# A transformer block on eight cores: second-norm scales by pairs, mixing between the read-out sums, and a bank wait of its own

### Which function is being tuned?

```python
def layernorm(x):                                   # eps 1e-5, gains 1 and offsets 0 in the inputs
    m = mean(x); return (x - m) / sqrt(var(x) + eps)

def ffn(x):                                         # channel mixing
    xp = shift_down_one_row(x)                      # the row before, zero for the first
    xr, xk = mu_r*x + (1-mu_r)*xp, mu_k*x + (1-mu_k)*xp
    return sigmoid(xr @ W_r.T) * (square(relu(xk @ W_k.T)) @ W_v.T)

def delta(x):
    q, k, v = split(x @ gates_w + gates_b); lr = x @ lr_w + lr_b
    k = k / norm(k)
    u = solve_triangular(tril(k @ k.T, -1) + I, v)
    return (q @ k.T) @ (lr * u) @ out_w + out_b     # linear: q @ (k.T @ (lr*u)); no mask

x = x + 0.5 * ffn(layernorm(x))
a = layernorm(x)
a = a + delta(layernorm(a))
a = a + relu(layernorm(a) @ w1 + b1) @ w2 + b2
x = x + a
x = x + 0.5 * ffn(layernorm(x))
```

### What was edited?

In the delta rule, the product of the old state for rows 0 to 127 waits for the state addition that frees its own PSUM tile, and that for rows 128 to 255 for the next one; before, both waited for the last addition. In the second half, the 1/std and offset of the second norm are made for two groups of rows at a time, not for all four; the scaled rows of groups 2 and 3 go to a part of BT that is free by then, not to the two halves of lnb2; the mixing for k does blocks 0 to 3 ahead of the third gate, and blocks 4 to 7 in pairs behind the first and the second residual addition of the next turn; the first three relus of the key sums stand ahead of the first norm's second pair of scales; and the second sigmoid stands behind all four scalings of the second norm. The transposes' order in SyncE's list follows.

```diff
--- before.py
+++ after.py
@@ -855,7 +855,7 @@
                 if m == 0:
                     return
                 if j < 2:
-                    pe.wait_ge(S.c_ga, 8 * m)
+                    pe.wait_ge(S.c_ga, 8 * m - 1 + j)
                 else:
                     pe.wait_ge(S.c_u, 4 * m + j - 1)
                 for ik in range(NCT):
@@ -1425,6 +1425,11 @@
         def v_bank(f, j):
             return (16 * (f + 1) + (5, 11, 13, 15)[j]) % 3
 
+        def ln2(a, j):
+
+
+            return lnb2[:, C * j:C * (j + 1)] if j < 2 else BT[a % 3][:, C * (j - 2):C * (j - 1)]
+
         def pe_b(pe):
             def row_mm(bank, lhs, j, rhs):
                 for h in range(2):
@@ -1598,14 +1603,15 @@
             def bn2(a, j):
                 g = 4 * a + j
                 v.wait_ge(S.b_x2, g + 1)
-                v.wait_ge(S.b_rs2, a)
+                v.wait_ge(S.b_rs2, 2 * a + j // 2 - 1)
                 stats(x1i[:, C * (g % 8):C * (g % 8 + 1)], S.b_bn2, S.b_st2, g, mw)
 
-            def nb_2(a):
-                v.wait_ge(S.b_rs2, a + 1)
-                v.wait_ge(S.b_x2n, 4 * a)
-                v.e.scalar_tensor_tensor(out=nbs[:, 4:8], in0=mw[:, 0:8:2], scalar=-1.0, in1=rss[:, 4:8],
-                                         op0=ALU.mult, op1=ALU.mult).then_inc(S.b_nb2, 1)
+            def nb_2(a, p):
+                lo = 4 + 2 * p
+                v.wait_ge(S.b_rs2, 2 * a + p + 1)
+                v.wait_ge(S.b_x2n, 4 * a + 2 * p - 2)
+                v.e.scalar_tensor_tensor(out=nbs[:, lo:lo + 2], in0=mw[:, 4 * p:4 * p + 4:2], scalar=-1.0,
+                                         in1=rss[:, lo:lo + 2], op0=ALU.mult, op1=ALU.mult).then_inc(S.b_nb2, 1)
 
             def mix_sub(f, k):
                 v.e.tensor_sub(BT[f % 3][:, 512 * k:512 * (k + 1)], ln3T[:, LNP * k + LNO:LNP * k + LNO + 512],
@@ -1663,8 +1669,14 @@
                 if a < NM:
                     a1_add(a, 0)
                     bn1(a, 0)
+                if f >= 0:
+                    mix_k(f, range(4, 6))
+                if a < NM:
                     a1_add(a, 1)
                     bn1(a, 1)
+                if f >= 0:
+                    mix_k(f, range(6, 8))
+                if a < NM:
                     a1_add(a, 2)
                     nb_1(a, 0)
                     bn1(a, 2)
@@ -1700,19 +1712,22 @@
                     o_add(f, 0)
 
                 if a < NM:
-                    for j in range(4):
+                    for j in range(3):
                         x2_add(a, j)
                         bn2(a, j)
-                    nb_2(a)
+                    x2_add(a, 3)
+                    nb_2(a, 0)
+                    bn2(a, 3)
+                    nb_2(a, 1)
 
                 if f >= 0:
                     t3(f, 1)
                     o_add(f, 1)
+                if a < NM:
+                    mix_k(a, range(4))
+                if f >= 0:
                     t3(f, 2)
                     o_add(f, 2)
-                if a < NM:
-                    mix_k(a, range(8))
-                if f >= 0:
                     t3(f, 3)
                     o_add(f, 3)
 
@@ -1757,21 +1772,24 @@
                 a_.e.activation(out=r2_sb[:, C * (j % 2):C * (j % 2 + 1)], in_=ABC[r_bank(f, j)][:, :], func=AF.Sigmoid
                                 ).then_inc(S.b_sig, 1)
 
-            def scales2(a):
-                a_.wait_ge(S.b_st2, 4 * (a + 1))
-                a_.e.activation(out=lgs[:, 4:8], in_=mw[:, 1:8:2], func=AF.Ln, bias=ccols[:, 0:1]).then_inc(S.b_lg2, 1)
-                a_.wait_ge(S.b_lg2, a + 1)
-                a_.wait_ge(S.b_nb2, a)
-                a_.e.activation(out=rss[:, 4:8], in_=lgs[:, 4:8], func=AF.Exp, scale=ccols[:, 1:2]).then_inc(S.b_rs2, 1)
+            def scales2(a, p):
+                n, lo = 2 * a + p, 4 + 2 * p
+                a_.wait_ge(S.b_st2, 4 * a + 2 * p + 2)
+                a_.e.activation(out=lgs[:, lo:lo + 2], in_=mw[:, 4 * p + 1:4 * p + 4:2], func=AF.Ln, bias=ccols[:, 0:1]
+                                ).then_inc(S.b_lg2, 1)
+                a_.wait_ge(S.b_lg2, n + 1)
+                a_.wait_ge(S.b_nb2, n - 1)
+                a_.e.activation(out=rss[:, lo:lo + 2], in_=lgs[:, lo:lo + 2], func=AF.Exp, scale=ccols[:, 1:2]
+                                ).then_inc(S.b_rs2, 1)
 
             def norm2(a, j):
                 g = 4 * a + j
-                a_.wait_ge(S.b_nb2, a + 1)
+                a_.wait_ge(S.b_nb2, 2 * a + j // 2 + 1)
                 if j < 2:
                     a_.wait_ge(A1_T[j % 2], 32 * (a + 1))
                 else:
-                    a_.wait_ge(X2_T[j % 2], 32 * a + 16)
-                a_.e.activation(out=lnb2[:, C * (j % 2):C * (j % 2 + 1)], in_=x1i[:, C * (g % 8):C * (g % 8 + 1)],
+                    a_.wait_ge(S.b_hmm, 8 * (a + 1))
+                a_.e.activation(out=ln2(a, j), in_=x1i[:, C * (g % 8):C * (g % 8 + 1)],
                                 func=AF.Identity, scale=rss[:, 4 + j:5 + j], bias=nbs[:, 4 + j:5 + j]
                                 ).then_inc(S.b_x2n, 1)
 
@@ -1782,19 +1800,20 @@
                     norm1(a, 0)
                     norm1(a, 1)
                 if f >= 0:
-                    k_relu(f, 0)
+                    for dk in range(3):
+                        k_relu(f, dk)
                 if a < NM:
                     scales1(a, 1)
                 if f >= 0:
-                    k_relu(f, 1)
+                    k_relu(f, 3)
                 if a < NM:
                     norm1(a, 2)
                 if f >= 0:
-                    k_relu(f, 2)
+                    k_relu(f, 4)
                 if a < NM:
                     norm1(a, 3)
                 if f >= 0:
-                    for dk in range(3, NCT):
+                    for dk in range(5, NCT):
                         k_relu(f, dk)
                 if a < NM:
                     for dk in range(NCT):
@@ -1802,18 +1821,14 @@
                 if f >= 0:
                     sig(f, 0)
                 if a < NM:
-                    scales2(a)
-                if f >= 0 and a == NM:
-                    sig(f, 1)
-                if a < NM:
+                    scales2(a, 0)
                     norm2(a, 0)
                     norm2(a, 1)
-                if f >= 0 and a < NM:
-                    sig(f, 1)
-                if a < NM:
+                    scales2(a, 1)
                     norm2(a, 2)
                     norm2(a, 3)
                 if f >= 0:
+                    sig(f, 1)
                     sig(f, 2)
                     sig(f, 3)
 
@@ -1837,18 +1852,16 @@
             q.wait_ge(S.c_w, NT)
             load_bt(1)
             q.wait_ge(S.m_mm, NCT)
-            def tr(dst, pitch, off, j, sem):
-                q.e.dma_start(out=kq(dst, pitch)[:, :, off + 128 * j:off + 128 * (j + 1)],
-                              in_=lnb2[:, C * (j % 2):C * (j % 2 + 1)], transpose=True).then_inc(sem[j % 2], 16)
-
             def a1_tr(a, j):
                 q.wait_ge(S.b_a1n, 4 * a + j + 1)
-                tr(BT[a % 3], 512, 0, j, A1_T)
+                q.e.dma_start(out=kq(BT[a % 3], 512)[:, :, 128 * j:128 * (j + 1)],
+                              in_=lnb2[:, C * (j % 2):C * (j % 2 + 1)], transpose=True).then_inc(A1_T[j % 2], 16)
 
             def x2_tr(a, j):
                 q.wait_ge(S.b_x2n, 4 * a + j + 1)
                 q.wait_ge(S.b_carry, a + 1)
-                tr(ln3T, LNP, LNO, j, X2_T)
+                q.e.dma_start(out=kq(ln3T, LNP)[:, :, LNO + 128 * j:LNO + 128 * (j + 1)],
+                              in_=ln2(a, j), transpose=True).then_inc(X2_T[j % 2], 16)
 
             def store(f, j):
                 g = 4 * f + j
@@ -1879,11 +1892,9 @@
                 if a < NM:
                     x2_tr(a, 1)
                     x2_tr(a, 2)
+                    x2_tr(a, 3)
                 if f >= 0:
                     store(f, 1)
-                if a < NM:
-                    x2_tr(a, 3)
-                if f >= 0:
                     next_x1(f, 1)
                     store(f, 2)
                     next_x1(f, 2)
```

### What did one profiled run look like?

One profiled execution on the slowest core, in us unless ns is written; L12 is line 12 of the kernel. 1 busy time (PEld: TensorE's weight loads), 2 busy tenths in 40 slices (PEclk: granted clock), 3 DMA queues, 4 the chain that ended last, 5 costly groups with the idle time before them and its releaser, 6 DMA issues.

```text
span 3514.0 us, 46276 instructions; the slowest of 8 cores (3496.7 to 3514.0 us)
## 1 busy us (share of the span) xinstructions
PE 3215.5 (92%) x16147; PEld 1503.6 (43%) x16466; DVE 2155.5 (61%) x2987; ACT 1295.6 (37%) x1695; POOL 249.6 (7%) x140
## 2 busy tenths in 40 slices
PE   5598988997999999999999987999999999999998
PEld 2243434443544444444444433444444444444443
DVE  4787888853454445444544346666666666666665
ACT  3365565663333333333333113333333333333332
POOL 2316317000000000000000000000000000000000
PEclk9799999998999999999999999999999999999999
DMA  9567768663212111211124732333333333333321
GB/s 203 173 206 210 222 210 230 190 168 112 49 37 61 37 49 37 61 37 49 37 49 84 151 77 45 83 84 83 84 85 84 84 84 84 84 84 84 84 67 59
DMA packets 480739, 351.53 MB, mean 100 GB/s; under 512 B 405376, under 2 KB 405376, under 8 KB 480512
## 3 DMA queue, kind: packets, MB, share of 16 engines
q1 hardware_dynamic: 462496, 306.53, 33.1%
q0 software_dynamic: 16288, 41.95, 5.7%
q10 hardware_dynamic: 1728, 0.08, 0.1%
HBM read 181.78 MB, written 88.08 MB: 77 GB/s over the span
## 4 chain that ended last, share of the span: by engine, by line
PE 66%; DVE 14%; issue 8%; DMA 6%; ACT 5%; SPq 1%; DVEq 0%; ACTq 0%; another core or an unknown queue 0%
PE PX L1439 6%; PE PW L1439 5%; PE PA L1432 4%; PE PTU L1432 4%; PE PB L1432 4%; PE PB L923 3%; PE PA L863 3%; PE PX L775 3%; PE PW L775 3%; DMA ln3T<-lnb 3%; PE PB L863 3%; DVE bnA L1573 3%; PE PA L923 3%; PE PW L287 2%; PE PX L287 2%
## 5 line engine op out<-in xcount | busy, mean ns | idle before, releaser
L287 PE MATMUL PW<-xkT,wk_s 128*128 128x512 bf16 x501 | 125.4, 391 | 53.3 <-DVE xkT L393 26.3
L1173 ACT ACTIVATE S_b<-S_f 128x1024 bf16<-128x1024 f32 x120 | 126.8, 1057 | 120.4 <-DVE S_f L1065 111.6
L1439 PE MATMUL PX<-xkh,wk_s 128*128 128x512 bf16 x508 | 133.7, 409 | 29.5 <-ACT r_sb L1745 29.3
L1439 PE MATMUL PW<-xkh,wk_s 128*128 128x512 bf16 x497 | 129.6, 403 | 33.8 <-ACT r_sb L1745 28.0
L1038 DVE SCALAR_TENSOR_TENSOR nb_Q<-cst,PW 128x512 bf16<-128x512 f32 x96 | 66.0, 687 | 151.9 <-PE PW L828 94.6
L923 PE MATMUL PA<-wt,khat 128*128 128x512 bf16 x482 | 126.7, 379 | 7.0 <-DVE S_f L1065 5.9
L1439 PE MATMUL PW<-bt,w_s 128*128 128x512 bf16 x497 | 121.4, 383 | 11.9 <-DMA bt<-lnb 11.1
L1055 DVE TENSOR_SCALAR wt<-ut,lr_c 128x1024 bf16<-128x1024 bf16 x64 | 31.1, 486 | 163.7 <-ACT ut L1167 163.7
L923 PE MATMUL PB<-wt,khat 128*128 128x512 bf16 x497 | 127.5, 379 | 0.8
L1065 DVE TENSOR_TENSOR S_f<-S_f,PA 128x1024 f32<-128x1024 f32 x56 | 68.1, 1216 | 93.8 <-PE PA L906 93.8
L1158 ACT ACTIVATE nb_MT<-PW 128x512 bf16<-128x512 f32 x96 | 57.2, 595 | 183.2 <-PE PW L839 183.2
(11 more groups left out here) (264 smaller groups left out, 6593.8 us busy)
## 6 DMA issues: line engine op xcount, KB each, us to landing
x0a<-X SPq DMA_DIRECT2D x64, 512.0 KB, 6.0
X1S<-x1b SPq DMA_DIRECT2D x64, 512.0 KB, 3.6
x1i<-X1S SPq DMA_DIRECT2D x64, 512.0 KB, 4.0
OUT<-x1i SPq DMA_DIRECT2D x64, 512.0 KB, 2.7
x0b<-X SPq DMA_DIRECT2D x15, 2048.0 KB, 10.7
A0N<-a0nb SPq DMA_DIRECT2D x64, 256.0 KB, 4.1
xtok<-A0N SPq DMA_DIRECT2D x16, 1024.0 KB, 5.5
pstg<-WG POOLq DMA_DIRECT2D x24, 512.0 KB, 7.1
```

The lines of the kernel that those rows point to most:

```text
L287: i = pe.e.matmul(WX[dk % 2][:, :], wk_s[:, C * ck + 128 * dk:C * ck + 128 * (dk + 1)], XK[m % 2][:, 512 * ck:512 * (ck + 1)], start=(ck = ...
L1173: a.e.activation(out=S_b[:, C * ik:C * (ik + 1)], in_=S_f[:, C * ik:C * (ik + 1)], func=AF.Identity).then_inc(S.c_sb, 1)
L1439: i = pe.e.matmul(bank[:, :], w[:, C * ck + 128 * dk:C * ck + 128 * (dk + 1)], rhs[:, 512 * ck:512 * (ck + 1)], start=(ck == 0), stop=(ck ...
```

### What were the times without the change?

| what | value |
|---|---|
| median of 3 runs | 3540.22 us (3525.41 to 3645.16) |
| profiled execution, its time | 3515.5 us |
| its span, slowest core | 3514.0 us (cores 3496.7 to 3514.0) |
| mean granted TensorE clock, slowest core | 0.969 |
| TensorE busy | 3215.5 us, 92% |
| VectorE busy | 2155.5 us, 61% |
| ScalarE busy | 1295.6 us, 37% |
| from 2600 to 2697 us: TensorE, VectorE, ScalarE busy | 91.76, 68.73, 33.56 us of 97.00, clock 1.00 |
| start to start of successive sums of 16 matmuls there (y, r, v, w2) | 3.45 us |

### What happened to the run time?

Faster: a run takes 2.9% less time than it did.

The changed kernel took 3428.95 us (median of 4 runs, 3416.86 to 3445.26) against 3538.23 us before; the ratio is 0.9706, 95% interval 0.9649 to 0.9762, so it is 2.9% faster. The profiled execution took 3429.63 us (before 3515.5, shorter than any other execution of that kernel on record).

A forecast was written before the change was run, and what follows sets the result against it. TensorE was taken to bound the second half, idle repeatedly only at the key sums. 29 - 3 + 10 = 36 us off 3540 gave 3504; with an earlier run at 3525, the forecast was 3500 us, range 3475 to 3534.

The forecast's parts named there:

- the third key sum's wait: Second half, key sums: the third sum's 28.0 us wait was expected to keep its end, with 3 us charged in all.
- The fourth sum's wait: Second half, key sums: this wait goes as the second relu directly follows the first, worth 1.95 us a tile, 29 us.
- the wait for the own bank: Delta rule: it removes most of 9.7 us in the window shown, some 10 us over all tiles.
- The last tile: The last tile loses 2 to 3 us, and the first tile wins as much.
- The sum behind it: VectorE: from 2658.8, 6.15 and 4.8 us lead to 2669.75; first key sum 1 us late, third addition slips 0.8 us.
- the gate waits hardly move: Second norm: scalings start earlier, but the second sigmoid still follows the fourth, so gate waits hardly change; no size given.
- The named way to a slower time: Four mixing blocks delay first scalings by 4.8 us: about 3 us net lost per tile, near 3575 us; slower-by-over-2% chance 0.03.

### Why the prediction fell short

The forecast was 36 us less, 3500 us with a range of 3475 to 3534. Measured were 2.9%, some 104 us by the ratio and 85.9 us between the two profiled spans. The direction was right; two terms were missed, the third key sum's wait and the clock.

**Main cause, as the runs show it.** TensorE stood still at two key sums of each tile (the sums of 8 matmuls with W_k), and both waits had to go. (1) The relu of the second key sum stood behind the logarithm of the first norm's second pair; that cost the fourth key sum 29.3 us. Moving the relu alone made the kernel 1.0% faster (ratio 0.9902); taking the move out of the changed kernel cost 1.5%. (2) The third key sum waited 28.0 us for a relu that needs the statistics of the first two residual additions, and these came late on VectorE. The delay came from the turn before: the last two scalings of the second norm waited in ScalarE's list until DMA transposes had emptied the memory they write, and the third sigmoid, the third gate, the mixing and those additions followed one after the other. Memory of their own (with the transposes' order that goes with it), added to the relu order and the delta rule's wait, gives 0.9739, the changed kernel's 0.9706 within the intervals, with no scales by pairs and no moved mixing; a turn takes 84.44 us where the relu order alone left 86.86, and the third key sum waits 10.9 us in place of 30.3. The changed kernel with the memory shared again gives 0.9886. Its third key sum still waits 8.9 us only, since the moved mixing alone brings the first additions forward, but the third value sum (16 matmuls with W_v) then waits 44.6 us over 15 turns for the second sigmoid, which stands behind the waiting scalings.

**What was right.** The fourth sum's wait went wholly, as forecast (29 us). In the delta rule the wait for the own bank was forecast at 10 us and the stretch became 13.4 us shorter, from 1004.1 to 990.7; the one other kernel without that part kept 1004.2, those with it took 989 to 991. The last tile was to lose 2 to 3 us and the first to win as much; 2.4 were lost and 4.1 won.

**The step that failed: the third key sum's wait.** The prediction said that it would keep its end, and charged 3 us for the mixing moved between the additions; it fell from 28.0 to 8.9 us, a gain of 19. The start of that step came true: the first addition begins as soon as its read-out sum ends (bracket: idle time and what ended it). The sum behind it was mis-sized: two additions with their statistics (6.15 us) and two pairs of mixing blocks (4.8), 10.95 us, were to bring the third addition 0.9 us behind the time at which TensorE is ready for the first key sum. The trace of after shows 9.84 us (2527.80 to 2537.64), with a pair at 1.95 (2530.77 to 2532.72), and the third addition 0.24 us ahead of the first key sum (VectorE, then TensorE):

```profile
2527.80 1.28 DVE L1557 SCALAR_TENSOR_TENSOR a1b<-x1i,rs,PA 128x1024 f32<-128x1024 f32 x1 [0.83 <-PE PA L1437]
...
2530.77 0.71 DVE L1617 TENSOR_TENSOR bt<-ln3T 128x512 bf16<-128x512 bf16 x2
2531.39 1.41 DVE L1631 SCALAR_TENSOR_TENSOR xkh<-bt,muk_c,ln3T 128x512 bf16<-128x512 bf16 x2
2532.72 1.27 DVE L1557 SCALAR_TENSOR_TENSOR a1b<-x1i,rs,PB 128x1024 f32<-128x1024 f32 x1
...
2537.64 1.27 DVE L1557 SCALAR_TENSOR_TENSOR a1b<-x1i,rs,PTU 128x1024 f32<-128x1024 f32 x1
2538.83 0.15 DVE L1593 SCALAR_TENSOR_TENSOR nbs<-mv,rss 128x2 f32<-128x2 f32 x1
...
2537.88 1.89 PE L1444 MATMUL PW<-xkh,wk_s 128*128 128x512 bf16 x8
```

The offset (L1593) follows it at once, since ScalarE has the scale ready by 2537.83; before, VectorE waited for that scale:

```profile
2671.05 0.16 DVE L1588 SCALAR_TENSOR_TENSOR nbs<-mv,rss 128x2 f32<-128x2 f32 x1 [0.86 <-ACT rss L1727]
```

Counted from the first key sum the offset came 2.22 us behind it in that turn (2668.83) and comes 0.95 us behind it now, 1.27 us earlier, and so do the scalings and the relu that the third key sum waits for. The 1.1 us of the mis-sized sum are nearly all of it.

**What the prediction did not see: the third sigmoid.** It said that "the gate waits hardly move", since the second sigmoid still follows the fourth scaling. It looked at the second sigmoid and not at the third. In the trace of before, ScalarE's list shows the third one behind a wait for a DMA:

```profile
2644.41 1.23 ACT L1774 ACTIVATE lnb<-x1i,nbs,rss 128x1024 bf16<-128x1024 f32 x1
2647.57 1.24 ACT L1774 ACTIVATE lnb<-x1i,nbs,rss 128x1024 bf16<-128x1024 f32 x1 [1.93 <-DMA ln3T<-lnb]
2648.72 1.00 ACT L1757 ACTIVATE r_sb<-PA 128x1024 f32<-128x1024 f32 x1
```

The fourth scaling waits 1.93 us for the transpose of the second group to land; the third sigmoid follows at 2648.72, its gate at 2649.82, then the eight mixing blocks, then the next turn's first residual addition at 2662.76, whose statistics lead to the relu that the third key sum waits for. ScalarE's waits of that kind summed to 33.9 us in 15 turns:

```profile
ACT lnb L1774 <- DMA ln3T<-lnb: 33.9, 15, 3.6
```

An engine that is idle 63% of the span was the link: it was not busy, but what stood behind the wait was needed some 25 us later on TensorE. In the changed kernel the moved mixing and the memory each shorten the third key sum's wait: it is 8.9 us with both, 8.9 with the memory shared, 8.3 with the mixing put back in one piece (ratio 0.9723, the same time). With the memory shared the wait moves to the value sums; so the memory is the part that cannot be left out, and the moved mixing can. The named way to a slower time, the mixing pushing the first scalings back, did not come about: between the first and the last turn the first key sum started at most 0.2 us late.

**A cost that was left out: the clock behind the gaps.** The prediction priced the gaps at their own length and put nothing on the clock. A turn fell by 89.12 - 84.48 = 4.64 us. The fourth sum's wait is 29.3 / 15 = 1.95 of it, the third's (28.0 - 8.9) / 15 = 1.27. Of the other 1.4 us, about a third are small waits of the value and read-out sums (6.9 us over 15 turns); the rest fits the granted clock. Before, it was 0.98 on average over 14 turns and 0.57 in the 8 us after one turn's gap; after, 1.00. The turns of one trace show its price: before, the 4 turns at 1.00 took 87.88 us on average and all 14 took 89.12, so the lower clock cost 1.24 us a turn, some 17 us. In the kernel with the relu order put back, one gap of 2.5 us a turn was left; 5 turns at 1.00 took 86.28 us and 9 at 0.98 took 88.12, which makes 16.6 us, and with its wait of 37.4 us the 54 us that it lost. The Trainium skill, "TensorE: Matmul & The Clock Gate", Part 1, says that 1.2 GHz is the state of an engine that has been idle and that activity lifts it to 2.4; the traces agree in part: 0.57 (of 2.4 GHz) after the gaps of one turn and 1.00 without gaps, but 1.00 too in 4 turns with the same gaps. No run changed the clock by itself: its share is read from turns that differ in it, and why it fell in some turns and not in others stays open.

**New and small.** The last scaling of the first norm now stands two relus later, so w1 waits for its transpose in 5 turns, 16.7 - 11.2 = 5.5 us. The last turn, with no read-out to cover the mixing, waits 6.9 us at its first key sum (before, 4.8), and the first key sum of the first turn waits 2.9 us, where it had no wait.

### What carries over to other kernels?

When an engine with an in-order list waits for a DMA to free a buffer, follow everything behind that wait in the list, not only the next instruction: 2 us of an engine that is idle 63% of the span came back as a gap on the bounding engine some 25 us later. When a wait on the bounding engine is gone, look where it went: with the memory shared and the mixing moved, the third key sum waited 8.9 us in all and the value sums 44.6. A gap on TensorE should be priced at its own length and, where the granted clock in the trace falls behind it, at the slower matmuls after it (here 1.24 us a turn), and so the last gap closed may be worth more than the first. A reordering that only moves work within free time (the split mixing) should be tried without the rest before it is credited.

### What was not expected of the hardware?

The same order of work did not cost the same in every turn: before, the eight key sums of a turn took about 18.8 us in some turns and 20.4 in others, and the granted clock was 1.00 from 2600 to 2697 us and 0.57 from 2404 to 2412, though the key sums of both turns hold the same two gaps. With all 8 cores in dense matmuls the clock of the changed kernel still stood at 1.00 over 1182 us on the slowest core, and at 0.997 or more on the others over the same turns.
